# The query-side bias term of an attention exponent as a row factor from VectorE, in place of six matmuls into the scores

## The chip, the cores and the metric

The kernel runs on one core of a Trainium2 chip. The metric is the time of one execution on the device in microseconds (us); lower is better. Before the change it is 1219.61 us, the median of three runs (1218.94 to 1220.07). All arithmetic is float32; large products are made of three matmuls on split operands (a high part, a low part).

## The reference

64 graphs of 128 nodes with 256 features pass through four stages; after each stage the input is added and the rows are normalised (mean and variance over the features). Stage 0 (letter m) is a mean over neighbours, stage 2 (h) an attention with eight heads, stage 3 (k) a three-hop transition. The change is in stage 1 (a), which for each graph is

```
query = x @ Wq.T + bq          # x: 128 x 256
keyt  = x @ Wk.T + bk
value = x @ Wv.T + bv
weight = query @ keyt.T        # 128 x 128
weight = adj * exp(weight)
weight = weight / sum(weight, axis=2)
out = weight @ value
```

The kernel doesn't form query and key. With A = Wq.T Wk the exponent is x A x.T, plus a term of the key node alone (from bq), plus a term of the query node alone, r = x (Wq.T bk), plus the constant bq.bk. The sum in the denominator runs over the key nodes, so a factor that depends on the query node alone stands in numerator and denominator alike.

## The kernel before, in words

Two graphs form a pair, and the 32 pairs pass through the four stages as a software pipeline: step t works on stage m of pair t, a of pair t-1, h of pair t-2 and k of pair t-3. Of the 35 steps, 29 (t = 3 to 31) have all four stages; 28 of them are the body of a loop that every engine runs (`Fori(4, pairs)`). Below, a full step is called a pass. The work of each engine is written out by hand in one fixed order, and the stages are interleaved in it; an engine never takes an instruction ahead of an earlier one. Semaphores tie the engines together.

Names that matter here, all of one pair (two graphs side by side): `x1` is the input of stage a (128 nodes x 2 x 256), `x1T` and `xT_a_hi`, `xT_a_lo` its transpose and that transpose's two parts. Nodes lie on the partitions in `x1` and in the rows of the scores. The scores go into a PSUM bank called `a_S`: first six matmuls put r into it (`Wrow` with `xT_a`, three products for each of two halves of the features), then eight matmuls add `x1T` times `GT` (`GT` holds A x.T and the key term). ScalarE reads the bank through exp, with the constant as its bias, into `ae`; POOL multiplies by the adjacency into `ap`; ScalarE and POOL split `ap` into `aP_hi` and `aP_lo`; TensorE multiplies with the values, whose last column is ones, into the banks `a_PV0`, `a_PV1`, so that column 256 of the bank is the denominator. VectorE takes its reciprocal (`arden`, L1176) and makes `h_a` (L1179).

Work of other stages that stands beside it: on VectorE, behind `xT_a_lo` (L1099), come `ks` (two columns of a bank, L1107) and `diag` (two instructions, L1113), for which TensorE waits in the product `k_sj` (L640); later `ktr` (two instructions, L1163), for which TensorE waits in the transpose `k_T` (L689). On POOL stand, in this order: `exs`, `adjm_lo`, `mix`, `x1b` (L390 to L404), and after `ae` has come: `ap`, `aP_lo`, `x2b` (L409 to L416). After `h_a` VectorE makes `ky_lo` (L1187, L1189), which TensorE needs for the products `k_TT`.

Of the kernel before, what the change touches and what calls it, by code (L numbers as in the profile page):

```python
# [76 lines left out]
m_deg m_sum m_h m_mv m_ve m_rstd x1_made  # L77
a_p a_rden a_h a_mv a_ve a_rstd x2_made x1_bias
h_mrow h_m2 h_mneg h_ex h_sum h_mix h_nmx h_e h_r h_p
h_h h_mv h_ve h_rstd x3_made x2_bias  # L80
k_leaky k_e k_w k_den k_tr k_sum k_h k_mv k_ve k_rstd y_made
ident halves in_m in_p in_q in_a in_h in_k weights_mm weights_ev weights_hi weights_lo gate""".split()

WEIGHTS = {"m": 1, "v": 3, "a": 7, "h": 9, "k": 12}

# [15 lines left out]
def build(nc, x, xt, adj, adjt, mask, maskT, wm, wq, wk, wvT, bv, columns, wqkv, wout, bout, wkvT, kab, wk3, bk3, out):  # L103
# [6 lines left out]
    with ExitStack() as ctx:  # L110
# [17 lines left out]
        A = parts("A", C, D)  # L128
        Wrow = parts("Wrow", C, 128)
        Wv = parts("Wv", C, D)  # L130
# [36 lines left out]
        av = parts("av", G, D + 2)  # L167
        arden = sb("arden", G)

# [171 lines left out]
        def _(pool):  # L341
            pool.memset(ident[:], 0.0).then_inc(S["ident"], 1)
            pool.memset(minus_half[:], -0.5).then_inc(S["halves"], 1)
            pool.memset(ones[:], 1.0).then_inc(S["halves"], 1)
            pool.wait_ge(S["ident"], 1)
            pool.affine_select(out=ident[:], in_=ident[:], compare_op=ALU.not_equal, fill=1.0, base=0,
                               pattern=[[-1, 128]], channel_multiplier=1).then_inc(S["ident"], 1)
            pool.wait_ge(S["halves"], 2)

# [89 lines left out]
        def _(pe):  # L439
# [14 lines left out]
            def products_rows():  # L454

                pe.wait_ge(S["in_q"], 16 * loads["q"])
                for c in range(C):
                    for o in range(C):
                        pe.matmul(bank_rows[:, c * 128:(c + 1) * 128], wq_in[:, o, c * 128:(c + 1) * 128],
                                  bk_in[:, o].broadcast_to([128, 128]), start=o == 0, stop=o == C - 1)  # L460
                for c in range(C):
                    for o in range(C):
                        pe.matmul(bank_cols[:, c:c + 1], wk_in[:, o, c * 128:(c + 1) * 128], bq_in[:, o],
                                  start=o == 0, stop=o == C - 1)
                    for i, v in enumerate((awi_in, awj_in)):
# [12 lines left out]
            def step(t, stages, before):  # L478
# [163 lines left out]
                if "a" in stages:  # L642
                    claim("a_G")
                    weights("a")
                    pe.wait_ge(S["a_xlo"], made("a"))
                    for o in range(C):
# [15 lines left out]
                if "a" in stages:  # L662
                    claim("a_S")
                    b = bank_of("a_S")
                    for c in range(C):
                        product3(b[:, 0:G * N], part(Wrow, every, c), part(xT["a"], every, c), c == 0, False, True)
                    pe.wait_ge(S["a_xT_read"], made("a"))
                    pe.wait_ge(S["a_G_read"], made("a"))
                    for g in range(G):
                        for c in range(C):  # L670
                            mm = pe.matmul(b[:, g * N:(g + 1) * N], x1T[:, c, g * N:(g + 1) * N], GT[:, c, g * N:(g + 1) * N],
                                           start=False, stop=c == C - 1, skip_group_check=True)
                    mm.then_inc(S["a_S_made"], 1)
# [71 lines left out]
        def _(act):  # L745
# [8 lines left out]
            def weights_products():  # L754
                act.wait_ge(S["weights_mm"], 1)
                copy(A[0][:], chunks(bank_A)).then_inc(S["weights_hi"], 1)
                copy(Wrow[0][:], bank_rows[:, 0:D].rearrange("p (c n) -> p c n", c=C)).then_inc(S["weights_hi"], 1)
                for i in range(2):
                    copy(Wy2[0][:, :, D + i:D + i + 1], bank_cols[:, (1 + i) * C:(2 + i) * C].unsqueeze(2)).then_inc(S["weights_hi"], 1)

            def weights_values():
                act.wait_ge(S["in_a"], 16 * loads["a"])
                copy(Wv[0][:], wv_in).then_inc(S["weights_hi"], 1)
                act.wait_ge(S["halves"], 2)
                copy(av[0][:, :, D:D + 2], ones[:, 0:2 * G].rearrange("p (g n) -> p g n", g=G)).then_inc(S["weights_hi"], 1)
# [12 lines left out]
            def step(t, stages):  # L778
# [79 lines left out]
                if "a" in stages:  # L858
                    act.wait_ge(S["a_xlo"], made("a"))
                    if later("a"):  # L860
# [118 lines left out]
        def _(dve):  # L979
# [15 lines left out]
            def weights_products():  # L995
# [5 lines left out]
                lo(A, chunks(bank_A), every)  # L1001
                lo(Wrow, bank_rows[:, 0:D].rearrange("p (c n) -> p c n", c=C), every)
                for i in range(2):
# [24 lines left out]
            def step(t, stages):  # L1028
# [143 lines left out]
                if "a" in stages:  # L1172
                    dve.wait_ge(S["x1_bias"], made("a"))
                    for g in range(G):
                        dve.wait_ge(S[f"a_PV{g}_made"], made("a"))
                        dve.reciprocal(arden[:, g:g + 1], bank[BANK[f"a_PV{g}"]][:, D:D + 1]).then_inc(S["a_rden"], 1)  # L1176
                    for g in range(G):
                        dve.wait_ge(S["a_rden"], 2 * (made("a") - 1) + g + 1)
                        dve.scalar_tensor_tensor(out=hh["a"][:, g], in0=bank[BANK[f"a_PV{g}"]][:, 0:D], scalar=arden[:, g:g + 1],  # L1179
# [123 lines left out]
```

## Time and profile before

| what | value |
| --- | --- |
| median of three runs | 1219.61 us |
| profiled execution, span on the core | 1220.1 us (the page gives the span alone) |
| TensorE (PE) busy | 1125.6 us, 92% |
| VectorE (DVE) busy | 1079.9 us, 89% |
| ScalarE (ACT) busy | 687.0 us, 56% |
| POOL busy | 412.9 us, 34% |
| mean granted TensorE clock | 0.983 |

The page also prints the chain of work that ended last; its shares by engine are

```profile
PE 59%; DVE 31%; issue 7%; SPq 1%; ACT 1%; DVEq 1%; DMA 0%; POOL 0%; POOLq 0%; ACTq 0%
```

The chain is followed back from the last instruction, at each step to what released it. A busy share says how long an engine worked, not whether anything waited for it. Matmuls overlap, so the sum of their durations is larger than the time they take together. POOL's spans are rough. Times in rows are us from the start of the span; durations marked ns are means.

### The profile page before, as it was taken

The page shows a single profiled execution, that of the slowest core. Times are in us where ns is not written, and L with a number is a line of the kernel's source. Part 1 is how long each engine was busy: PE and PEld are TensorE (multiplying, and loading weights), DVE is VectorE, ACT ScalarE, POOL GpSimd, SP SyncE. Part 2 cuts the span into 40 slices and gives each one's busy share as a digit, 9 for nine tenths or more (in the row PEclk, how much of TensorE's full clock was granted, in tenths as well). Part 3 has the DMA queues.
Part 4 walks back from the last instruction along what each step waited for, and adds up shares of the span by engine and source line. Part 5 has one row for each costly group of instructions (what it writes and reads, how often), then busy time and mean ns, then how long its engine had stood idle before and what let it go on. Part 6 is the DMA issues. An engine that isn't in the chain of part 4 may idle for free.

```text
span 1220.1 us, 30887 instructions
## 1 busy us (share of the span) xinstructions
PE 1125.6 (92%) x9012; PEld 1022.8 (84%) x9012; DVE 1079.9 (89%) x4017; ACT 687.0 (56%) x2125; POOL 412.9 (34%) x648
## 2 busy tenths in 40 slices
PE   5799999999999999999999999999999999999885
PEld 4788888888888888888888888888888888888864
DVE  4589999999999999999999999999999999999874
ACT  3365665555565556566555556565656655555651
POOL 1232334342243333233434224333323343422320
PEclk8899999999999999999999999999999999999997
DMA  7011111111111111111111111111111111110000
GB/s 247 23 35 30 49 48 48 35 40 38 32 48 48 38 46 30 32 48 48 48 36 41 37 32 48 48 37 47 30 32 48 48 48 35 40 38 15 19 15 18
DMA packets 58280, 52.63 MB, mean 43 GB/s; under 512 B 13840, under 2 KB 53648, under 8 KB 58256
## 3 DMA queue, kind: packets, MB, share of 16 engines
q1 hardware_dynamic: 58256, 52.33, 14.6%
q8 instruction: 12, 0.20, 0.1%
q14 instruction: 12, 0.10, 0.0%
HBM read 43.92 MB, written 8.39 MB: 43 GB/s over the span
## 4 chain that ended last, share of the span: by engine, by line
PE 59%; DVE 31%; issue 7%; SPq 1%; ACT 1%; DVEq 1%; DMA 0%; POOL 0%; POOLq 0%; ACTq 0%
PE bank L442 14%; PE bank L443 14%; PE bank L444 14%; DVE work L1057 9%; DVE work L1071 5%; PE bank L567 5%; PE bank L553 5%; DVE ktr L1163 4%; PE bank L504 3%; PE bank L536 3%; DVE diag L1113 2%; DVE av_lo L1156 2%; DVE kw L1147 1%; DVE kw L1127 1%; SPq L246 1%
## 5 line engine op out<-in xcount | busy, mean ns | idle before, releaser
L747 ACT ACTIVATE work<-bank 128x512 f32<-128x512 f32 x320 | 177.4, 603 | 163.0 <-PE bank L444 161.0
L790 ACT ACTIVATE work<-work,hnmx 128x128 f32<-128x128 f32 x512 | 198.7, 393 | 95.3 <-DVE hnmx L1062 95.3
L1071 DVE SCALAR_TENSOR_TENSOR work<-work,hr,mix 128x128 f32<-128x128 f32 x512 | 163.0, 380 | 4.5
L442 PE MATMUL bank<-xT_h_hi,Wqkv_hi 128*128 128x256 f32 x512 | 144.8, 283 | 1.3 <-DVE xT_h_lo L1224 1.3
L443 PE MATMUL bank<-xT_h_lo,Wqkv_hi 128*128 128x256 f32 x512 | 144.4, 282 | 0.0
L444 PE MATMUL bank<-xT_h_hi,Wqkv_lo 128*128 128x256 f32 x512 | 144.3, 282 | 0.0
L1057 DVE CUSTOM_DVE_ANT_0 work<-bank,mneg 128x128 f32<-128x128 f32 x512 | 117.3, 284 | 3.1
L409 POOL TENSOR_TENSOR ap<-ae,adj1T 128x256 f32<-128x256 f32 x32 | 23.5, 735 | 240.6 <-ACT ae L890 240.6
L442 PEld LDWEIGHTS bank<-xT_h_hi,Wqkv_hi 128*128 128x128 f32 x512 | 97.6, 191 | 1.8 <-issue 1.0
L790 ACT ACTIVATION_READ_ACCUMULATOR work<-work,hnmx 128x1 f32 x512 | 97.9, 191 | 0.0
L443 PEld LDWEIGHTS bank<-xT_h_lo,Wqkv_hi 128*128 128x128 f32 x512 | 97.6, 191 | 0.0
L444 PEld LDWEIGHTS bank<-xT_h_hi,Wqkv_lo 128*128 128x128 f32 x512 | 97.5, 190 | 0.0
L442 PE MATMUL bank<-Wy_hi,xT_k_hi 128*128 128x258 f32 (+1 forms) x256 | 93.4, 365 | 3.1 <-DVE xT_k_lo L1085 1.5
L358 POOL TENSOR_SCALAR ve_h<-mv_h 128x2 f32<-128x2 f32 x32 | 7.3, 228 | 250.3 <-DVE mv_h L1045 250.3
L444 PE MATMUL bank<-Wy_hi,xT_k_lo 128*128 128x258 f32 (+1 forms) x256 | 88.3, 345 | 0.0
L443 PE MATMUL bank<-Wy_lo,xT_k_hi 128*128 128x258 f32 (+1 forms) x256 | 88.2, 345 | 0.0
L536 PE MATMUL bank<-work 64*128 64x128 f32 x1024 | 75.3, 287 | 3.4 <-DVE hmx L1057 3.4
L442 PE MATMUL bank<-Wo_hi,oT_hi 128*128 128x256 f32 x256 | 74.9, 293 | 0.0
L536 PEld LDWEIGHTS bank<-work 64*128 64x128 f32 x1024 | 63.0, 189 | 12.1 <-issue 3.9
L443 PE MATMUL bank<-Wo_lo,oT_hi 128*128 128x256 f32 x256 | 72.3, 282 | 0.0
L444 PE MATMUL bank<-Wo_hi,oT_lo 128*128 128x256 f32 x256 | 71.8, 280 | 0.0
L553 PE MATMUL bank<-identity,work 128*128 128x128 f32 x512 | 69.8, 276 | 1.1 <-DVE work L1071 1.1
(191 smaller groups left out, 3693.4 us busy)
## 6 DMA issues: line engine op xcount, KB each, us to landing
adj<-in_adj_rows SPq DMA_DIRECT2D x96, 128.0 KB, 2.1
x0T<-in_x_T SPq DMA_DIRECT2D x32, 256.0 KB, 2.8
x<-in_x SPq DMA_DIRECT2D x32, 256.0 KB, 2.7
out<-y SPq DMA_DIRECT2D x32, 256.0 KB, 2.2
adj0T<-in_adj_T SPq DMA_DIRECT2D x32, 128.0 KB, 2.1
adj1T<-in_adj_T SPq DMA_DIRECT2D x32, 128.0 KB, 2.1
work<-in_L_gnn_W_qkv SPq DMA_DIRECT2D x1, 1536.0 KB, 9.2
mrow<-in_nodemask SPq DMA_DIRECT2D x32, 32.0 KB, 2.5
```

The costliest lines, as they stand in the source:

```text
L442: pe.matmul(o, lhs[0], rhs[0], start=first, stop=False, skip_group_check=skip)
L443: pe.matmul(o, lhs[0], rhs[1], start=False, stop=False, skip_group_check=skip)
L444: return pe.matmul(o, lhs[1], rhs[0], start=False, stop=last, skip_group_check=skip)
L504: mm = pe.transpose(b[:, c, g], src[:, g, c * 128:(c + 1) * 128], ident[:])
L536: mm = pe.matmul(b[:, m * N:(m + 1) * N], qT[rows, m, g * N:(g + 1) * N], kT[rows, m, g * N:(g + 1) * N], start=True, stop=True)
L553: mm = pe.transpose(bank_of(name)[:, m * N:(m + 1) * N], hs[:, g, 4 * i + m], ident[:])
L567: mm = pe.matmul(b[64 * odd:64 * odd + 64, m * N:(m + 1) * N], hv[:, g, h * DH:(h + 1) * DH], pT[:, g, 4 * odd + m], start=True, stop=True)
L747: return act.activation(dst, src, ACT.Copy)
L790: act.activation(hs[:, g, h], hs[:, g, h], ACT.Exp, bias=hnmx[:, g, h:h + 1], scale=DH ** -0.5, accum_out=hden[:, g, h:h + 1]).then_inc(S[ ...
L1057: last = dve.tensor_tensor_reduce(hs[:, g, h], bank[BANK[f"h_S{g}{half}"]][:, m * N:(m + 1) * N], mneg[:, g], 1.0, -BIG, ALU.add, ALU.max, ...
L1071: last = dve.scalar_tensor_tensor(out=hs[:, g, h], in0=hs[:, g, h], scalar=hr[:, g, h:h + 1], in1=mix[:, g], op0=ALU.mult, op1=ALU.add)
L1163: dve.tensor_scalar(kt[:, g], kw[:, g], krden[:, g:g + 1], None, ALU.mult).then_inc(S["k_tr"], 1)
```

## The change

TensorE no longer puts r into the scores: the six matmuls and the weights `Wrow` are gone, and the bank starts with the product of `x1T` and `GT`. The row vector Wq.T bk is instead made once, spread over all partitions (`wrow_bc`). In each step VectorE makes r as a column with two `tensor_tensor_reduce` of 128 x 256 (`x1` times `wrow_bc`, summed), behind `xT_a_lo`. ScalarE makes `aer` = exp(r + constant), 128 x 2, behind `ae`, whose exp has no bias now. At the end VectorE multiplies the denominator by `aer`, takes the reciprocal and multiplies it by `aer` again, where it took the reciprocal alone. The order of all else stays.

```diff
@@ TensorE: once, then each step
-                for c in range(C):
-                    for o in range(C):
-                        pe.matmul(bank_rows[:, c * 128:(c + 1) * 128], wq_in[:, o, c * 128:(c + 1) * 128],
-                                  bk_in[:, o].broadcast_to([128, 128]), start=o == 0, stop=o == C - 1)
+                for o in range(C):
+                    pe.matmul(bank_rows[:, 0:D], bk_in[:, o].broadcast_to([128, 128]), wq_in[:, o], start=o == 0, stop=o == C - 1)
...
-                    for c in range(C):
-                        product3(b[:, 0:G * N], part(Wrow, every, c), part(xT["a"], every, c), c == 0, False, True)
                     pe.wait_ge(S["a_xT_read"], made("a"))
                     pe.wait_ge(S["a_G_read"], made("a"))
...
-                                           start=False, stop=c == C - 1, skip_group_check=True)
+                                           start=c == 0, stop=c == C - 1)
@@ ScalarE
-                    act.activation(ae[:], bank[BANK["a_S"]][:, 0:G * N].rearrange("p (g n) -> p g n", g=G), ACT.Exp,
-                                   bias=cq_col[:, 0:1]).then_inc(S["a_S_read"], 1)
+                    act.activation(ae[:], bank[BANK["a_S"]][:, 0:G * N].rearrange("p (g n) -> p g n", g=G), ACT.Exp).then_inc(S["a_S_read"], 1)
+                    act.wait_ge(S["a_xlo"], 3 * made("a"))
+                    if later("a"):
+                        act.wait_ge(S["a_rden"], 6 * (made("a") - 1))
+                    act.activation(aer[:], ar[:], ACT.Exp, bias=cq_col[:, 0:1]).then_inc(S["a_er"], 1)
@@ VectorE, behind xT_a_lo
+                    dve.wait_ge(S["x1_made"], 2 * made("a"))
+                    gate()
+                    for g in range(G):
+                        dve.tensor_tensor_reduce(aprod[:, g], x1[:, g], wrow_bc[:], 1.0, 0.0, ALU.mult, ALU.add, ar[:, g:g + 1]).then_inc(S["a_xlo"], 1)
@@ VectorE, ahead of h_a
+                    dve.wait_ge(S["a_er"], made("a"))
                     for g in range(G):
                         dve.wait_ge(S[f"a_PV{g}_made"], made("a"))
-                        dve.reciprocal(arden[:, g:g + 1], bank[BANK[f"a_PV{g}"]][:, D:D + 1]).then_inc(S["a_rden"], 1)
-                    for g in range(G):
-                        dve.wait_ge(S["a_rden"], 2 * (made("a") - 1) + g + 1)
+                        dve.tensor_tensor(aden[:, g:g + 1], bank[BANK[f"a_PV{g}"]][:, D:D + 1], aer[:, g:g + 1], ALU.mult).then_inc(S["a_rden"], 1)
+                    dve.wait_ge(S["a_rden"], 6 * (made("a") - 1) + 2)
+                    for g in range(G):
+                        dve.reciprocal(aden[:, g:g + 1], aden[:, g:g + 1]).then_inc(S["a_rden"], 1)
+                    dve.wait_ge(S["a_rden"], 6 * (made("a") - 1) + 4)
+                    for g in range(G):
+                        dve.tensor_tensor(arden[:, g:g + 1], aden[:, g:g + 1], aer[:, g:g + 1], ALU.mult).then_inc(S["a_rden"], 1)
+                    dve.wait_ge(S["a_rden"], 6 * made("a"))
```

On VectorE, in the loop's body, this stands from `xT_a_lo` to `diag` before the change:

```order
L1099 TENSOR_TENSOR xT_a_lo<-bank,xT_a_hi 128x512
L1106 ISA
L1107 COPY ks<-bank 128x2
L1106 REGISTER_ALU
L1107 COPY ks<-bank 128x2
L1113 TENSOR_SCALAR diag<-identity,ks 128x128 x2
```

And after it, at the same place (the line numbers shift by a few; `aprod` and `ar` are the products and the sums):

```order
L1100 TENSOR_TENSOR xT_a_lo<-bank,xT_a_hi 128x512
L1101 REGISTER_ALU
L1104 ISA aprod,ar<-x,wrow_bc 128x256
L1104 ISA ar 128x1
L1104 ISA aprod,ar<-x,wrow_bc 128x256
L1104 ISA ar 128x1
L1111 ISA
L1112 COPY ks<-bank 128x2
L1111 REGISTER_ALU
L1112 COPY ks<-bank 128x2
L1118 TENSOR_SCALAR diag<-identity,ks 128x128 x2
```

The two reductions stand ahead of `ks` and `diag`, in the stretch for whose end TensorE waits.

On TensorE, in the loop's body, the scores stood so before the change (Wrow is the row term, GT and x1T the rest):

```order
L442 MATMUL bank<-xT_a_hi,Wrow_hi 128x256
L443 MATMUL bank<-xT_a_lo,Wrow_hi 128x256
L444 MATMUL bank<-xT_a_hi,Wrow_lo 128x256
L442 MATMUL bank<-xT_a_hi,Wrow_hi 128x256
L443 MATMUL bank<-xT_a_lo,Wrow_hi 128x256
L444 MATMUL bank<-xT_a_hi,Wrow_lo 128x256
L671 MATMUL bank<-GT,x1T 128x128 x4
```

After it, at the same place, between the two halves of the products with `Wy`:

```order
L445 MATMUL bank<-Wy_hi,xT_k_lo 128x512
L443 MATMUL bank<-Wy_hi,xT_k_hi 128x512
L444 MATMUL bank<-Wy_lo,xT_k_hi 128x512
L445 MATMUL bank<-Wy_hi,xT_k_lo 128x512
L668 MATMUL bank<-GT,x1T 128x128 x4
L443 MATMUL bank<-Wy_hi,xT_k_hi 128x512
```

The six matmuls are gone, and nothing else moved past them.

## Rows read from the trace of the kernel before

**Rows 1.** Waits of TensorE: engine, line, waited for: us in total, times, longest.

```profile
PE bank L640 <- DVE diag L1113: 37.8, 32, 1.5
```

**Rows 2.** Timeline of TensorE in one pass: start, us, engine, line, operation.

```profile
640.08 0.28 PE L442 MATMUL bank<-xT_a_hi,Wrow_hi 128*128 128x256 f32 x1
...
640.80 1.06 PE L671 MATMUL bank<-GT,x1T 128*128 128x128 f32 x8
```

**Rows 3.** Timeline of VectorE in the same pass, up to `diag`.

```profile
629.24 0.69 DVE L1085 TENSOR_TENSOR xT_k_lo<-bank,xT_k_hi 128x512 fp32r<-128x512 f32 x1 [0.70 <-ACT xT_k_hi L747]
...
631.33 0.67 DVE L1099 TENSOR_TENSOR xT_a_lo<-bank,xT_a_hi 128x512 fp32r<-128x512 f32 x1
...
632.42 1.46 DVE L1113 TENSOR_SCALAR diag<-identity,ks 128x128 f32<-128x128 f32 x2
```

**Rows 4.** Timeline of POOL in the same stretch.

```profile
631.71 0.72 POOL L390 TENSOR_TENSOR exs<-ex,adj 128x256 f32<-128x256 f32 x1 [0.89 <-ACT ex L848]
632.39 0.73 POOL L393 TENSOR_TENSOR adjm_lo<-adj0T,adjm_hi 128x256 fp32r<-128x256 f32 x1
633.07 0.73 POOL L399 TENSOR_TENSOR mix<-exs,m 128x256 f32<-128x256 f32 x1
633.75 1.29 POOL L404 TENSOR_TENSOR x1b<-x,bv_bc 128x512 f32<-128x512 f32 x1
```

**Rows 5.** Timeline of VectorE and POOL later in the pass, around `ktr`.

```profile
642.34 1.13 DVE L1071 SCALAR_TENSOR_TENSOR work<-work,hr,mix 128x128 f32<-128x128 f32 x2
...
642.58 0.73 POOL L409 TENSOR_TENSOR ap<-ae,adj1T 128x256 f32<-128x256 f32 x1 [7.54 <-ACT ae L890]
644.28 0.74 POOL L411 TENSOR_TENSOR aP_lo<-ap,aP_hi 128x256 fp32r<-128x256 f32 x1 [0.97 <-ACT aP_hi L747]
644.98 1.29 POOL L416 TENSOR_TENSOR x2b<-x,bout_bc 128x512 f32<-128x512 f32 x1
...
644.52 1.83 DVE L1163 TENSOR_SCALAR ktr<-kw,krden 128x128 f32<-128x128 f32 x2
```

**Rows 6.** One tile's instructions: ns min/median/max, first and last start.

```profile
L1163 DVE TENSOR_SCALAR ktr<-kw,krden x64: 280/662/1325, 103.6 to 1208.0; 128x128 f32<-128x128 f32 x64
...
L1057 DVE CUSTOM_DVE_ANT_0 work<-bank,mneg x4: 273/278/278, 634.5 to 635.1; 128x128 f32<-128x128 f32 x4
...
L390 POOL TENSOR_TENSOR exs<-ex,adj x32: 725/727/1282, 59.1 to 1170.7; 128x256 f32<-128x256 f32 x32
```

**Rows 7.** Groups by line: count, busy us, mean ns of one, idle before them.

```profile
L1147 DVE CUSTOM_DVE_ANT_0 kw<-kz,adj 128x128 f32<-128x128 f32 x64 | 16.1, 289 | 3.3 <-ACT kz L876 0.7
...
L989 DVE TENSOR_TENSOR Wy_lo<-bank,Wy_hi 128x2 fp32r<-128x2 f32 x2 | 0.2, 150 | 0.0
...
L747 ACT ACTIVATE Wy_hi<-bank 128x2 fp32r<-128x2 f32 x2 | 0.2, 178 | 0.0
```

**Rows 8.** Timeline of ScalarE around `ae`.

```profile
641.37 0.40 ACT L790 ACTIVATE work<-work,hnmx 128x128 f32<-128x128 f32 x1
...
641.89 0.47 ACT L890 ACTIVATE ae<-bank,cq_col 128x256 f32<-128x256 f32 x1
```

**Rows 9.** Timeline of TensorE and VectorE from `k_T` to `k_TT`.

```profile
646.50 0.30 PE L689 MATMUL bank<-identity,ktr 128*128 128x128 f32 x1 [0.44 <-DVE ktr L1163]
...
649.12 0.23 DVE L1176 RECIPROCAL arden<-bank 128x1 f32<-128x1 f32 x2
649.32 0.88 DVE L1179 SCALAR_TENSOR_TENSOR h_a<-bank,arden,x1b 128x256 f32<-128x256 f32 x2
...
651.18 0.40 DVE L1187 TENSOR_TENSOR ky_lo<-bank,ky_hi 128x256 fp32r<-128x256 f32 x1
...
652.06 0.39 PE L442 MATMUL bank<-ky_hi,kT__hi 128*128 128x256 f32 x1
```

**Rows 10.** Start of the program: a TensorE wait, and busy time with granted clock (PEclk, ahead of DMA).

```profile
43.64 0.66 PE L504 MATMUL bank<-identity,x 128*128 128x128 f32 x4 [2.69 <-DVE x L1038]
...
45.00:55.00 10.00, 9.30 (x53) 9.09 (x53) 5.07 (x15) 2.80 (x5) 4.29 (x7) 0.67 0.14 43
```

More of the change, by code:

```diff
@@ L77 @@
 m_deg m_sum m_h m_mv m_ve m_rstd x1_made
-a_p a_rden a_h a_mv a_ve a_rstd x2_made x1_bias
+a_er a_p a_rden a_h a_mv a_ve a_rstd x2_made x1_bias
 h_mrow h_m2 h_mneg h_ex h_sum h_mix h_nmx h_e h_r h_p
@@ L81 @@
 k_leaky k_e k_w k_den k_tr k_sum k_h k_mv k_ve k_rstd y_made
-ident halves in_m in_p in_q in_a in_h in_k weights_mm weights_ev weights_hi weights_lo gate""".split()
-WEIGHTS = {"m": 1, "v": 3, "a": 7, "h": 9, "k": 12}
+ident in_m in_p in_q in_a in_h in_k weights_mm weights_ev weights_hi weights_lo gate""".split()
+WEIGHTS = {"m": 1, "v": 3, "a": 6, "h": 8, "k": 11}
 def former(product, stages, before):
@@ L128, in build @@
         A = parts("A", C, D)
-        Wrow = parts("Wrow", C, 128)
+        wrow_bc = sb("wrow_bc", D)
         Wv = parts("Wv", C, D)
@@ L167, in build @@
         av = parts("av", G, D + 2)
-        arden = sb("arden", G)
+        arden, ar, aer, aden = (sb(n, G) for n in "arden ar aer aden".split())
+        aprod = sb("aprod", G, D)
         mrow8, mcol8 = sb("mrow8", G, N, dt=U8), sb("mcol8", G, dt=U8)
@@ L342, in _ @@
             pool.memset(ident[:], 0.0).then_inc(S["ident"], 1)
-            pool.memset(minus_half[:], -0.5).then_inc(S["halves"], 1)
-            pool.memset(ones[:], 1.0).then_inc(S["halves"], 1)
-            pool.wait_ge(S["ident"], 1)
+            pool.memset(minus_half[:], -0.5).then_inc(S["ident"], 1)
+            pool.memset(ones[:], 1.0).then_inc(S["ident"], 1)
+            pool.wait_ge(S["ident"], 3)
             pool.affine_select(out=ident[:], in_=ident[:], compare_op=ALU.not_equal, fill=1.0, base=0,
                                pattern=[[-1, 128]], channel_multiplier=1).then_inc(S["ident"], 1)
-            pool.wait_ge(S["halves"], 2)
+            pool.wait_ge(S["ident"], 4)
             def gate():
@@ L644, in step @@
                     weights("a")
-                    pe.wait_ge(S["a_xlo"], made("a"))
+                    pe.wait_ge(S["a_xlo"], 3 * (made("a") - 1) + 1)
                     for o in range(C):
@@ L756, in weights_products @@
                 copy(A[0][:], chunks(bank_A)).then_inc(S["weights_hi"], 1)
-                copy(Wrow[0][:], bank_rows[:, 0:D].rearrange("p (c n) -> p c n", c=C)).then_inc(S["weights_hi"], 1)
                 for i in range(2):
@@ L763, in weights_values @@
                 copy(Wv[0][:], wv_in).then_inc(S["weights_hi"], 1)
-                act.wait_ge(S["halves"], 2)
+                act.wait_ge(S["ident"], 4)
                 copy(av[0][:, :, D:D + 2], ones[:, 0:2 * G].rearrange("p (g n) -> p g n", g=G)).then_inc(S["weights_hi"], 1)
@@ L858, in step @@
                 if "a" in stages:
-                    act.wait_ge(S["a_xlo"], made("a"))
+                    act.wait_ge(S["a_xlo"], 3 * (made("a") - 1) + 1)
                     if later("a"):
@@ L1001, in weights_products @@
                 lo(A, chunks(bank_A), every)
-                lo(Wrow, bank_rows[:, 0:D].rearrange("p (c n) -> p c n", c=C), every)
+                dve.tensor_copy(wrow_bc[:], bank_rows[:, 0:D]).then_inc(S["weights_lo"], 1)
                 for i in range(2):
@@ L1080, in step @@
                     normalize("m", x1, "x1_made")
+                    if later("a"):
+                        dve.wait_ge(S["a_er"], made("a") - 1)
                 if isinstance(t, int) and t == 1:
```

## The prediction

> **What bounds the kernel now.** I read the list of TensorE's waits first, then the timelines of one full pass engine by engine, because busy shares (TensorE 92%, VectorE 89%) leave open which of the two waits for the other. TensorE has one large wait per pass: for `diag`, 32 times, 37.8 us in all, so 1.18 us each [rows 1]; and a second, smaller one for `ktr`, 0.44 us [rows 9]. Between the two waits, and from the second to the next pass, it works without a break. So a pass has two halves. From `xT_k_lo`, which itself waits 0.70 us for what TensorE hands over, to `ktr` the last to arrive is VectorE [rows 3, 5]; from `k_T` to the hand-over it is TensorE. All that the change removes on TensorE, and most of what it adds on VectorE, lies in the first half, the one that VectorE sets.
>
> The reader should see a second thing in rows 3 to 5: what VectorE waits for there is often POOL. The second `diag` ends at 633.88, 0.81 us after POOL began `mix` (633.07) [rows 3, 4]. The second `ktr` ends at 646.35, 1.37 us after POOL began `x2b` (644.98) [rows 5]. Undisturbed such an instruction takes 0.28 us (the minimum of `ktr`, whose maximum is 1.325) [rows 6]. So it began its own work 0.53 us into a POOL instruction of 256 columns and 1.09 us into one of 512, both times some 0.2 us before the end that the row prints for POOL. The operation at L1071, with its inputs in SBUF, ends 0.89 us after `ap` began [rows 5]: the same wait. The reductions at L1057, one of whose inputs lies in PSUM, run in 0.273 to 0.278 us each right beside `x1b` [rows 4, 6]: no wait. And POOL can lose too: `exs` takes 0.727 us as a median and once 1.282 [rows 6].
>
> **The change part by part.**
>
> *Six matmuls gone.* They occupy TensorE from 640.08 to 640.80, 0.72 us a pass [rows 2], not the 6 x 0.28 that their durations add up to, since matmuls overlap. They lie between the two waits. Removed, they lengthen the wait for `ktr` and end nothing earlier: 0. Bounds: 0 and -0.72 us a pass, the latter if TensorE set this half; 1.18 us of waiting says that it doesn't.
>
> *Two reductions on VectorE behind `xT_a_lo`.* One of 128 columns takes 0.29 us with both inputs in SBUF [rows 7]; 256 columns against 512 differ by 0.67 - 0.40 = 0.27 us on this engine [rows 3, 9], so 128 more cost 0.14 and one reduction takes about 0.42 us; the next can be issued 0.35 behind it. Were nothing in the way, the two would delay `ks` and `diag` by 0.7 us. But `x1` and `wrow_bc` both lie in SBUF, and POOL runs `exs`, `adjm_lo`, `mix`, `x1b` back to back there [rows 4]. I take them to wait as `diag` and L1071 do:
> - The first is issued at about 631.93 (the end of `xT_a_lo`, 632.00, less the overlap of two VectorE instructions), inside `exs`. It begins at 631.71 + 0.53 = 632.24 and ends at 632.66. `adjm_lo`, due at 632.39, is held back for about 0.12, to 632.51.
> - The second, issued inside `adjm_lo`, begins at 632.51 + 0.53 = 633.04 and ends at 633.46. `mix` (0.68 behind `adjm_lo`, so due at 633.19) is held to about 633.31.
> - `ks` follows at 633.4 to 633.6; one small instruction takes about 0.15 [rows 7]. The first `diag` waits for `mix`: 633.31 + 0.53 + 0.28 = 634.12. `x1b` begins 0.68 behind `mix`, at 633.99.
> - The second `diag`, which used to slip in behind `mix`, now stands behind `x1b`: 633.99 + 1.09 + 0.28 = 635.36.
>
> That is 1.48 us later than 633.88. Bounds: if the reductions don't wait for POOL they are over at 632.70, `ks` at about 632.9, and the first `diag` is issued just as `adjm_lo` lets go (632.39 + 0.53 = 632.92); then both `diag` end where they did, and the term is 0, since their old wait for POOL covers the added 0.7. It can't be below 0: work is only added ahead of `diag`. Above, a `diag` missing one more gap has nothing left to wait for. I take 1.48, by the nearest rows with two SBUF inputs (L1071).
>
> The Trainium skill, page "SBUF — State Buffer", section "Who interferes with whom", states the same for this operand pattern: a VectorE instruction with two SBUF inputs contends with a GpSimd instruction that reads SBUF, and whichever comes first holds the shared ports for its whole instruction. By that rule the term is 1.48; L1057, with one input in PSUM and undisturbed, agrees with it [rows 6]. By the nearest row of the same operation (L1057 again, no wait) the term would be 0. No run here yet shows this reduction with two SBUF inputs beside POOL: L1147 runs in the 7.54 us in which POOL idles ahead of `ap` [rows 5].
>
> *`aer` on ScalarE.* 128 x 2; such an instruction takes 0.178 us [rows 7], and less than that of the engine's time, as instructions overlap. It delays the last group of exps, `aP_hi`, POOL's `aP_lo` and `x2b`, and with `x2b` the end of `ktr`, by 0 to 0.18 us. Against it, `ae` now begins earlier: it began at 641.89, 0.03 behind the end of the score matmuls (641.86), while ScalarE's previous exp ended at 641.77 [rows 2, 8]; with six matmuls fewer it can begin 0.12 earlier. Together 0, bounds -0.1 and +0.1. If `aP_lo` slipped by over 0.24 us (644.28 to 644.52, where `ktr` is issued) [rows 5], the first `ktr` would pass ahead of it; see the rivals.
>
> *Denominator.* Two reciprocals before, from 649.12 to `h_a` at 649.32: 0.20 us [rows 9]. After: three pairs of small instructions, each pair waiting for the one ahead: 0.23 us a pair [rows 9] and some 0.04 for the hand-over, 0.81 in all, so 0.6 more. All behind it on VectorE is later by that. `ky_lo` ends at 651.58 and would end at 652.19; TensorE's `k_TT` begins at 652.06 and sees VectorE's result 0.15 after its end (646.35 to 646.50), so it begins at 652.34: 0.28, say 0.25 us on the half that TensorE sets. The remaining 0.35 vanishes before the next pass, where VectorE waits 0.70 us for TensorE at `xT_k_lo`. Bounds: 0 (the small instructions overlap more) and 0.6.
>
> *TensorE's clock.* At the start of the program TensorE waited 2.69 us, and in the stretch from 45 to 55 the granted clock is 0.67 on average, so partly at 1.2 GHz, though TensorE was busy by then [rows 10]. The new wait for `diag` is 1.18 + 1.48 = 2.66 us. If the clock falls behind some of these waits, the work up to `k_T` slows, and there it has the wait for `ktr` as cover, 0.44 + 0.72 + what the lower clock eats. I put it between 0 (never) and 0.5 us a pass and take 0.15.
>
> *Startup.* One ScalarE copy of 256 columns less, the rest equal: under 0.5 us once; taken as 0.
>
> Sum: 29 full passes x (1.48 + 0.25 + 0.15) = 54.5 us. The three passes without all stages have fewer POOL instructions beside the reductions and change by at most 1 us each; 0.5 together. +55 us. The profiled execution has a span of 1220.1, 0.5 above the median, so profile and runs can be taken as one: 1219.6 + 55 = 1275 us. Its own range, from 29 x 1.5 to 29 x 2.4 us, is 1263 to 1289.
>
> **The rivals.**
> - *The reductions aren't held by POOL.* For it: L1057, the same operation, isn't [rows 6]. Against: its first input is in PSUM. Then 29 x 0.25 = 7 to 8 us, 1227; the wait of TensorE for `diag` stays 1.2.
> - *VectorE keeps the ports between its two reductions.* Then only the first waits (0.31); both end by 633.01, `adjm_lo` is pushed to about 632.86, the second `diag` ends 0.46 later than now: 29 x (0.46 + 0.25) = 21, 1240. For it: `exs` was held to 1.282 once [rows 6]. Against: in rows 3 and 4 POOL's next instruction always comes in between two `diag`.
> - *`ktr` slips ahead of `aP_lo`.* If ScalarE is later by 0.24 us relative to VectorE, the second `ktr` waits for `aP_lo` in place of `x2b` and ends some 0.85 earlier: 29 x (1.73 - 0.85) = 26, 1246.
> - *Faster: TensorE sets the first half after all.* Its six matmuls then pay 0.72 us a pass, 32 x 0.72 = 23: 1197, or 1204 with the denominator's 0.25. It decides if `diag` is ready when TensorE reaches `k_sj`, so if the 1.18 us of waiting is not VectorE's lateness. Against it stand 32 such waits of 32 [rows 1]. That the six matmuls stay is no rival: the order shows them gone.
>
> **How the numbers follow.** Forecast 0.69, not held 0.13, one wait only 0.08, `ktr` slips 0.05, faster 0.05. 0.2% is 2.4 us, about what a measurement of this kernel can tell from no change. Slower by more holds in all but the last case and a small part of the second (a denominator that costs nothing): slower 0.91, same 0.03, faster 0.06. The range leaves out the faster case and the far end of the clock term: 1226 to 1290.
>
> **What would show it.** Right: the wait for `diag` grows to about 2.7 us a pass; the second `diag` lasts about 1.3 us and ends 0.1 behind `x1b`; the first reduction lasts over 0.6 and the second over 0.8 us; `adjm_lo` or `mix` last longer than 0.73; a new wait of TensorE for `ky_lo` of some 0.25; the score matmuls are 0.72 earlier against `diag` and the wait for `ktr` longer. Wrong: reductions of 0.42 us each and a `diag` that ends where it did (rival one); the wait for `diag` unchanged and a shorter pass (faster); a `ktr` that lasts 0.28 (slip). A granted clock well below 0.98 over the loop would make the clock term the larger one.

## The result and the profile after

The changed kernel takes 1283.27 us (median of four runs, 1281.84 to 1286.34) against 1219.74 us for the kernel before in the same session (1218.94 to 1220.07): a ratio of 1.0523, 95% interval 1.0511 to 1.0536. It is 63.5 us slower; 55 were forecast, and 1275 us. The profiled execution has a span of 1282.0 us (before: 1220.1).

The list of TensorE's waits comes first again (us in total, times, longest):

```profile
PE bank L639 <- DVE diag L1118: 84.1, 32, 2.8
...
PE bank L686 <- DVE ktr L1168: 3.5, 2, 2.4
```

The wait for `diag` went from 1.18 to 2.63 us a pass [rows 1]; the one for `ktr` [rows 9] is all but gone. The rest of the page shows it from outside. The busy shares hardly moved, while VectorE's busy time rose by 60 us (1079.9 before): in it stand the reductions themselves and also their waits, since an instruction that waits for POOL counts as busy, as the rows below show. TensorE's busy time rose too, from 1125.6 us, although it has six matmuls fewer per pass.

```profile
PE 1153.0 (90%) x8816; PEld 1050.4 (82%) x8816; DVE 1140.2 (89%) x4273; ACT 695.1 (54%) x2156; POOL 427.0 (33%) x648
...
DVE 43%; PE 42%; issue 9%; ACT 2%; SPq 1%; DVEq 1%; DMA 0%; POOL 0%; ACTq 0%; POOLq 0%
```

The second line is the chain that ended last, by engine; VectorE had 31% of it before. Now the place itself: the timeline of VectorE (start, us, line, operation), and that of POOL in the same stretch.

```profile
661.98 0.67 DVE L1100 TENSOR_TENSOR xT_a_lo<-bank,xT_a_hi 128x512 fp32r<-128x512 f32 x1
662.57 0.80 DVE L1104 CUSTOM_DVE_ANT_0 aprod<-x,wrow_bc 128x256 f32<-128x256 f32 x1
...
663.30 0.93 DVE L1104 CUSTOM_DVE_ANT_0 aprod<-x,wrow_bc 128x256 f32<-128x256 f32 x1
...
664.16 0.21 DVE L1112 COPY ks<-bank 128x2 f32<-128x2 f32 x2
664.41 1.70 DVE L1118 TENSOR_SCALAR diag<-identity,ks 128x128 f32<-128x128 f32 x2
```

```profile
662.36 0.73 POOL L391 TENSOR_TENSOR exs<-ex,adj 128x256 f32<-128x256 f32 x1 [0.89 <-ACT ex L844]
663.04 0.90 POOL L394 TENSOR_TENSOR adjm_lo<-adj0T,adjm_hi 128x256 fp32r<-128x256 f32 x1
663.91 0.90 POOL L400 TENSOR_TENSOR mix<-exs,m 128x256 f32<-128x256 f32 x1
664.77 1.26 POOL L405 TENSOR_TENSOR x1b<-x,bv_bc 128x512 f32<-128x512 f32 x1
```

This is what rows 3 and 4 have become. The reductions last 0.80 and 0.93 us instead of 0.42; `adjm_lo` and `mix` last 0.90 instead of 0.73, so each engine gives way to the other in turn. `ks` is late, the first `diag` slips in behind `mix`, and the second ends at 664.41 + 1.70 = 666.11, 0.08 us behind the end of `x1b` (666.03). Counted from the start of `xT_a_lo` that is 4.13 us, against 2.55 before.

The second reading is TensorE and its clock: its row behind the wait, then windows of the same pass (busy us and count of PE, PEld, DVE, ACT, POOL, then the granted clock as a share of 2.4 GHz, DMA share, GB/s).

```profile
666.26 1.06 PE L639 MATMUL bank<-diag,ones 128*128 128x128 f32 x4 [2.76 <-DVE diag L1118]
```

```profile
664.00:666.20 2.20, 0.00 (x0) 0.00 (x0) 2.16 (x7) 0.00 (x0) 2.03 (x2) 1.00 0.62 120
666.20:669.60 3.40, 3.34 (x16) 3.35 (x16) 3.33 (x23) 1.65 (x8) 0.00 (x0) 0.53 0.12 45
669.60:673.00 3.40, 3.40 (x33) 2.99 (x32) 3.10 (x20) 3.04 (x12) 0.00 (x0) 0.97 0.00 0
```

TensorE sits idle while the clock is still granted in full, and when it goes on the clock is 0.53, nearly the lower of its two levels (1.2 GHz). The same matmul, the last of twelve with A, here and in the kernel before:

```profile
669.46 0.41 PE L445 MATMUL bank<-xT_a_hi,A_lo 128*128 128x256 f32 x1
```

```profile
635.84 0.28 PE L444 MATMUL bank<-xT_a_hi,A_lo 128*128 128x256 f32 x1
```

The twelve take 2.90 us together where they took 1.65. A lower clock comes back in all 29 full passes (0.50 to 0.69 over the 3.4 us behind the wait, against 1.00 in every full pass of the kernel before), but its cost is uneven. In 23 of them `k_T` follows 12.7 to 12.9 us behind `diag`; in the other six, one in five or so, it is 14.0 to 14.1, and there the clock is low for longer:

```profile
742.20:745.60 3.40, 3.38 (x16) 3.40 (x16) 3.33 (x23) 1.65 (x8) 0.00 (x0) 0.50 0.12 46
745.60:749.00 3.40, 3.40 (x25) 2.95 (x25) 2.18 (x13) 2.67 (x11) 0.00 (x0) 0.60 0.00 0
```

The mean over the span fell from 0.983 to 0.937.

### The profile page after: what moved, and what is told of

Read it like the earlier page. It is cut to its first block, busy times and chain, and to the rows that moved or that the text cites. A ratio compares the mean times of both kernels' runs of the same rounds, so it can differ in the third digit from the quotient of the medians.

```text
span 1282.0 us, 30960 instructions
## 1 busy us (share of the span) xinstructions
PE 1153.0 (90%) x8816; PEld 1050.4 (82%) x8816; DVE 1140.2 (89%) x4273; ACT 695.1 (54%) x2156; POOL 427.0 (33%) x648
## 4 chain that ended last, share of the span: by engine, by line
DVE 43%; PE 42%; issue 9%; ACT 2%; SPq 1%; DVEq 1%; DMA 0%; POOL 0%; ACTq 0%; POOLq 0%
PE bank L443 13%; PE bank L444 12%; PE bank L445 12%; DVE work L1070 11%; DVE work L1056 7%; DVE diag L1118 3%; DVE aprod L1104 2%; PE bank L503 2%; DVE xT_m_lo L1089 2%; DVE h_a L1191 2%; ACT xT_k_hi L744 1%; DVE stats_a L1195 1%; DVE av_lo L1161 1%; DVE hr L1067 1%; PE bank L566 1%
## 5 line engine op out<-in xcount | busy, mean ns | idle before, releaser
L1070 DVE SCALAR_TENSOR_TENSOR work<-work,hr,mix 128x128 f32<-128x128 f32 x512 | 196.8, 446 | 4.5
L639 PE MATMUL bank<-diag,ones 128*128 128x128 f32 x128 | 30.6, 380 | 84.1 <-DVE diag L1118 84.1
L639 PEld LDWEIGHTS bank<-diag,ones 128*128 128x128 f32 x128 | 23.5, 259 | 89.4 <-issue 89.4
L535 PE MATMUL bank<-work 64*128 64x128 f32 x1024 | 88.9, 322 | 4.5 <-DVE hmx L1056 4.5
L535 PEld LDWEIGHTS bank<-work 64*128 64x128 f32 x1024 | 75.4, 222 | 15.2 <-issue 10.1
```

The source lines that it names most:

```text
L535: mm = pe.matmul(b[:, m * N:(m + 1) * N], qT[rows, m, g * N:(g + 1) * N], kT[rows, m, g * N:(g + 1) * N], start=True, stop=True)
L639: mm = pe.matmul(bank_of("k_sj")[:, g * N:(g + 1) * N], ones[:], diag[:, g], start=True, stop=True)
L1070: last = dve.scalar_tensor_tensor(out=hs[:, g, h], in0=hs[:, g, h], scalar=hr[:, g, h:h + 1], in1=mix[:, g], op0=ALU.mult, op1=ALU.add)
```

## The experiments

The theory: the two reductions have two SBUF inputs and wait for POOL; that, and not their own length, moves `diag`, and the longer wait costs clock on top. The rivals: VectorE's own added work; TensorE as the bound of the first half; and for the part beyond `diag`, a cause other than the clock.

One table serves all runs. It is worked out from the starts and ends of rows, as a mean over 27 full passes of each profiled execution, in us: from the start of `xT_a_lo` to the end of the second `diag`; from there to TensorE's `k_T`; from `k_T` to the next `xT_k_lo`; the whole pass (the missing 1.9 to 2.1 us is from `xT_k_lo` to `xT_a_lo`). The time is the median of the runs.

| kernel | to `diag` | to `k_T` | to `xT_k_lo` | pass | time |
| --- | --- | --- | --- | --- | --- |
| before | 2.55 | 12.62 | 18.78 | 36.04 | 1219.7 |
| after | 4.13 | 13.08 | 18.94 | 38.23 | 1283.3 |
| reductions early | 2.52 | 12.56 | 19.10 | 36.11 | 1223.8 |
| before + reductions | 4.16 | 13.15 | 18.67 | 38.03 | 1291.6 |
| before, no six matmuls | 2.55 | 12.47 | 18.78 | 35.89 | 1215.4 |
| after + 10 idle matmuls | 4.15 | 12.56 | 18.92 | 37.71 | 1272.3 |
| after + 20 idle matmuls | 4.15 | 13.67 | 18.93 | 38.84 | 1309.2 |
| after, POOL behind `diag` | 2.01 | 13.07 | 18.92 | 36.09 | 1221.4 |
| same, old denominator | 2.01 | 13.08 | 18.76 | 35.95 | 1216.5 |
| before, POOL held, `x2b` behind `ktr` | 1.57 | 12.00 | 19.76 | 35.42 | 1202.1 |
| early, POOL held, `x2b` behind `ktr` | 1.70 | 12.05 | 20.14 | 35.82 | 1213.1 |
| before, POOL held, `x2b` behind `work` | 1.57 | 12.04 | 18.72 | 34.42 | 1168.0 |
| early, POOL held, `x2b` behind `work` | 1.70 | 12.05 | 20.03 | 35.72 | 1206.2 |
| after, POOL held, `x2b` behind `work` | 2.01 | 12.06 | 19.79 | 35.95 | 1214.1 |

**POOL held back: the test of the wait.** VectorE's order stays as in the changed kernel; on POOL:

```diff
+                    if "k" in stages:
+                        pool.wait_ge(S["k_diag"], made("k"))
                     pool.wait_ge(S["h_ex"], made("h"))
...
                     pool.tensor_tensor(exs[:], ex[:], adj2[:], ALU.add).then_inc(S["h_sum"], 1)
```

> The changed kernel, VectorE's instructions and their order untouched; POOL alone waits for diag before it begins exs, adjm_lo, mix and x1b, so that it runs nothing beside the two reductions and diag. Theory (they are held by POOL): the reductions last about 0.42 us each, diag 0.28, and the second diag ends some 0.5 us earlier than in the kernel before (2.0 to 2.1 us behind the start of xT_a_lo, against 2.55 there and 4.13 in the changed kernel): 1283 - 29 x (2.1 + 0.4 of the clock) = 1210 to 1215 us, below the kernel before. Rival (VectorE's own work or the reduction's own length): the reductions stay at 0.80 and 0.93 us, and at most the wait for x1b goes, 1240 or more.

Measured: 1221.44 us, ratio 1.0017 [1.0006, 1.0028]. The two tiles over the whole run (ns min/median/max):

```profile
L1106 DVE CUSTOM_DVE_ANT_0 aprod<-x,wrow_bc x64: 413/418/771, 27.3 to 1135.8; 128x256 f32<-128x256 f32 x64
...
L1120 DVE TENSOR_SCALAR diag<-identity,ks x64: 279/284/288, 89.8 to 1201.9; 128x128 f32<-128x128 f32 x64
```

against these of the changed kernel:

```profile
L1104 DVE CUSTOM_DVE_ANT_0 aprod<-x,wrow_bc x64: 416/825/958, 27.6 to 1198.2; 128x256 f32<-128x256 f32 x64
...
L1118 DVE TENSOR_SCALAR diag<-identity,ks x64: 275/485/1300, 91.1 to 1265.4; 128x128 f32<-128x128 f32 x64
```

With POOL silent a reduction takes 0.418 us (0.42 had been estimated), and `diag` ends 2.01 us behind the start of `xT_a_lo`, 0.54 sooner than in the kernel before, though 0.77 us of work stands ahead of it. So VectorE's own work is not what the change costs: the waits for POOL are. The Trainium skill, page "SBUF — State Buffer", section "Who interferes with whom", states that a VectorE instruction with two SBUF inputs contends with a GpSimd instruction that reads SBUF; for this operation the run agrees, 418 ns alone and 825 beside POOL.

The time missed its expectation by 6 us, and the table says where: `k_T` comes 13.07 us behind `diag` and not 12.62, as `ktr` still waits for `x2b` and `x2b` is later. The row of `diag` on VectorE, and those of POOL later in the pass:

```profile
667.38 0.48 DVE L1120 TENSOR_SCALAR diag<-identity,ks 128x128 f32<-128x128 f32 x2
...
676.86 0.74 POOL L412 TENSOR_TENSOR ap<-ae,adj1T 128x256 f32<-128x256 f32 x1 [5.55 <-ACT ae L888]
678.75 0.74 POOL L414 TENSOR_TENSOR aP_lo<-ap,aP_hi 128x256 fp32r<-128x256 f32 x1 [1.15 <-ACT aP_hi L746]
679.44 1.27 POOL L419 TENSOR_TENSOR x2b<-x,bout_bc 128x512 f32<-128x512 f32 x1
```

The wait between `ap` and `aP_lo` is 1.15 us where it was 0.97 [rows 5], as it is in the changed kernel: this is `aer`, which ScalarE now does ahead of the last exps (0.286 us). And `ap` begins 9.00 us behind the end of `diag` (667.86) where it was 8.70 [rows 3, 5]. That is a new wait for POOL, made by the hold: `mix` now runs beside `hnmx` (a `tensor_scalar` of 4 columns, the scaled row maxima for ScalarE's exps), which takes 0.69 us; the kernel before has 0.17 there.

```profile
669.40 0.69 DVE L1063 TENSOR_SCALAR hnmx<-hmx 128x4 f32<-128x4 f32 x1
...
669.33 0.74 POOL L402 TENSOR_TENSOR mix<-exs,m 128x256 f32<-128x256 f32 x1
```

```profile
635.42 0.17 DVE L1062 TENSOR_SCALAR hnmx<-hmx 128x4 f32<-128x4 f32 x1
```

The exps wait for `hnmx` and then run without a break up to `ae`, so `ae`, `x2b`, `ktr` and `k_T` are all later by it: `k_T` comes 0.51 us later behind `diag` than in the next experiment (13.07 against 12.56), where POOL isn't held. Every kernel below in which POOL is held behind `diag` has this `hnmx`, 0.67 to 0.68 us as a mean.

**The reductions elsewhere.** Right behind `x1`, where VectorE waits for `xT_k_hi` and POOL runs nothing with two SBUF inputs:

```diff
                     normalize("m", x1, "x1_made")
...
+                    dve.wait_ge(S["x1_made"], 4 * (made("a") - 1) + 2)
...
+                    for g in range(G):
+                        dve.tensor_tensor_reduce(aprod[:, g], x1[:, g], wrow_bc[:], ...)
...
-                    for g in range(G):
-                        dve.tensor_tensor_reduce(aprod[:, g], x1[:, g], wrow_bc[:], ...)
```

> The two reductions stand right behind x1 on VectorE, where it waits 0.70 us a pass for xT_k_hi anyway and POOL runs no instruction with two SBUF inputs. Theory (held by POOL): each lasts about 0.42 us, the wait for diag is back at 1.2 to 1.4 us a pass, the granted clock at about 0.98, and only the denominator is left: 1226 to 1236 us. Rival (what costs is VectorE's own added work, wherever it stands): 0.77 us of it less 0.70 of idle time would bring it as low, so the place tells only together with the kernel that holds POOL back; but then the two would last as long here as in the changed kernel, 0.80 and 0.93 us.

Measured: 1223.76 us, 1.0029 [1.0017, 1.0042]; the wait for `diag` fell below that of the kernel before [rows 1], and the reductions last as long as when POOL is silent:

```profile
PE bank L639 <- DVE diag L1120: 32.9, 32, 1.5
```

```profile
L1089 DVE CUSTOM_DVE_ANT_0 aprod<-x,wrow_bc x64: 419/424/461, 24.6 to 1133.3; 128x256 f32<-128x256 f32 x64
```

That is 2 us less than the least that was expected. The same work, done some 3 us earlier in the pass, costs 4 us and not 63.

**The reductions alone.** The kernel before, six matmuls and old denominator kept, plus only the two reductions behind `xT_a_lo`, their result unused.

> The kernel before, six matmuls and all, plus the two reductions alone behind xT_a_lo (their result is not used). Theory: the whole chain comes with them, second diag behind x1b, +1.5 us a pass, wait for diag about 2.7 us, and the clock falls there too: 1270 to 1280 us, against 1283 for the whole change. Rival (VectorE's own work of 0.77 us, unheld): 1219.7 + 0 to 29 x 0.7 = 1220 to 1240.

Measured: 1291.57 us, 1.0606 [1.0553, 1.0660]. In the table `diag` comes 1.61 us later, so the chain is the reductions' alone; the other parts add nothing to it. The expectation was too low, and the four runs say why. They took 1278.8, 1286.3, 1296.9 and 1299.6 us with a mean granted clock of 0.961, 0.950, 0.932 and 0.931: the lower the clock, the longer the run. In the profiled one (the first) 15 of the 27 passes have `k_T` 12.64 us behind `diag`, as in the kernel before, and the others 13.4 to 14.7. Two windows of 40 us:

```profile
400.00:440.00 40.00, 36.79 (x297) 33.46 (x296) 37.38 (x143) 23.52 (x78) 13.85 (x20) 1.00 0.12 37
...
1000.00:1040.00 40.00, 37.23 (x292) 34.24 (x288) 34.90 (x132) 21.73 (x67) 13.96 (x22) 0.91 0.12 39
```

The wait for `diag` is there in all passes alike, and the clock falls behind some of them only. What decides it stays open. In three of the passes at low clock `k_T` is 14.6 to 14.7 us behind `diag`, in the others 13.4 to 13.6, where the changed kernel has 14.0 to 14.1 and 12.7 to 12.9. That would fit the six matmuls that this kernel keeps (0.72 us): where the clock is low, TensorE is the one that is late.

**No six matmuls, nothing in their place** (the row term is left out).

```diff
-                    for c in range(C):
-                        product3(b[:, 0:G * N], part(Wrow, every, c), part(xT["a"], every, c), c == 0, False, True)
...
-                                           start=False, stop=c == C - 1, skip_group_check=True)
+                                           start=c == 0, stop=c == C - 1)
```

> The kernel before without the six matmuls; the row term is left out and nothing takes its place. Theory: they lie in the half that VectorE sets, so nothing or up to 0.12 us a pass (ae begins earlier): 1216 to 1220 us, with the wait for ktr longer by about 0.7 us. Rival (TensorE sets the first half): 0.72 us x 32 = 23 less, 1197.

Measured: 1215.38 us, 0.9960 [0.9946, 0.9974], 4.4 us less; the pass 36.04 - 35.89 = 0.15 shorter, all of it in the stretch from `diag` to `k_T`. About that much, 0.12 us, `ae` was expected to begin earlier. The rival's 23 us are not there. What the matmuls leave shows as waiting for `ktr`, here and then in the kernel before:

```profile
PE bank L640 <- DVE diag L1111: 37.8, 32, 1.5
PE bank L687 <- DVE ktr L1161: 33.1, 31, 2.4
```

```profile
PE bank L689 <- DVE ktr L1163: 15.8, 31, 1.8
```

That is 0.56 us a pass more, which with the 0.15 makes the 0.72 that they took.

So in the best case, with a row factor that costs nothing, this change could have won 4.4 us.

**TensorE kept busy: the test of the clock.** In the changed kernel, ahead of the wait for `diag`:

```diff
+                    for _ in range(20):
+                        pe.matmul(bank_of("k_sj")[:, 256:384], ones[:], ident[:], start=True, stop=True)
                     pe.wait_ge(S["k_diag"], made("k"))
```

> The changed kernel with 20 matmuls of 128 columns without use (some 2.6 us) ahead of TensorE's wait for diag, so that it is busy in most of that wait. Theory: the granted clock no longer falls behind the wait, and the pass loses the 0.4 us by which TensorE's half was longer: about 1272 us, clock 0.98. Rival (the clock costs nothing, 0.4 us has another cause): 1283 or, if the matmuls end later than diag, more.

Measured: 1309.20 us, 1.0734 [1.0716, 1.0752], clock 0.988. The clock came back, but each of these matmuls shows as two records, 1280 in all for 32 passes, and they ended behind `diag`; the run doesn't tell the two apart. With 10 of them:

> The changed kernel with 10 matmuls without use ahead of TensorE's wait for diag, 20 having taken some 4.5 us and ended behind diag. Theory: these end about 0.3 us ahead of diag, the clock stays at about 0.98, and TensorE's half is no longer stretched: 1283 - 29 x (0.4 to 0.6) = 1265 to 1272 us. Rival (the clock costs nothing): 1283.

Measured: 1272.28 us, 1.0436 [1.0419, 1.0454]. Span and mean granted clock of the changed kernel:

```profile
core 0: 1282.0 us, clock 0.937
```

and of this one:

```profile
core 0: 1269.5 us, clock 0.984
```

Work without use makes the kernel 11.0 us faster by the medians. `diag` ends where it did (4.15), and `k_T` follows 12.56 us behind it, not 13.08. The lower clock thus costs 11.0 / 29 = 0.38 us a pass by the medians, 0.52 by the passes of the two profiles.

**The denominator.** The kernel with POOL held, and the two plain reciprocals of before in place of the three pairs (the row factor is then left out).

> The changed kernel with POOL held behind diag, as in the first of these, and the denominator made as in the kernel before, by two plain reciprocals, so that the row factor is left out. Forecast of the denominator's term: 0.25 us a pass, 29 x 0.25 = 7 less: 1221.4 - 7 = about 1214 us; by the traces so far (k_T to the next xT_k_lo 0.15 longer) about 1217. Rival (it costs nothing): 1221.

Measured: 1216.45 us, 0.9961 [0.9946, 0.9975], 5.0 less than with the pairs; from `k_T` to `xT_k_lo` 0.16 less, and the pass 0.14. In the changed kernel the wait that the pairs make is this (PEld is TensorE's weight load):

```profile
PEld bank L443 <- DVE ky_lo L1199: 10.3, 31, 0.8
```

0.33 us a pass, of which 0.16 reaches the end of the stretch.

**What POOL costs the kernel before.** If POOL holds VectorE up, the kernel before pays as well, in `diag` and `ktr` [rows 3, 5]. Both holds in it, `exs` behind `diag` as above, and:

```diff
+                    if "k" in stages:
+                        pool.wait_ge(S["k_tr"], 2 * made("k"))
...
                     pool.tensor_tensor(x2b[:], x2[:], bout_bc ...)
```

> The kernel before, with POOL held in two places: exs, adjm_lo, mix and x1b behind diag, and x2b behind ktr. If POOL's instructions set the end of diag and ktr there too, as the rows of the kernel before were read: diag 0.9 us earlier, ktr up to 1.0 earlier, of which TensorE lets through 0.4 or so: 29 x (0.9 to 1.3) less, 1182 to 1194 us. Rival (TensorE is as late by itself): 1215 to 1220.

Measured: 1202.09 us, 0.9853 [0.9837, 0.9870], 8 us above the expectation. `diag` is 0.98 us earlier and `ktr` no longer waits for `x2b`, but the stretch behind `k_T` is 0.98 longer: `x2b` now runs into the third group of `work` and `mix`, four instructions of 0.34 us that took 2.17 together (1.14 where nothing holds them), and transposes wait for them.

```profile
633.50 2.17 DVE L1075 SCALAR_TENSOR_TENSOR work<-work,hr,mix 128x128 f32<-128x128 f32 x4
...
633.46 1.27 POOL L420 TENSOR_TENSOR x2b<-x,bout_bc 128x512 f32<-128x512 f32 x1 [0.36 <-DVE ktr L1167]
```

So `x2b` was moved once more, behind all four groups (this wait stands in place of the one for `k_tr`):

```diff
+                    pool.wait_ge(S["h_p"], 4 * made("h"))
...
                     pool.tensor_tensor(x2b[:], x2[:], bout_bc ...)
```

> The kernel before with exs, adjm_lo, mix and x1b behind diag as before, but x2b held until VectorE has done all four groups of work and mix (L1075), since behind ktr it held up the third of them for 1.0 us and the transposes that wait for it. Theory: k_T to k_TT goes from 3.37 back to 2.39 us, the pass from 35.43 to about 34.5: 1202 - 29 x 0.95 = about 1174 us. Rival (the last to arrive there is TensorE itself): 1202.

Measured: **1167.98 us, 0.9574 [0.9558, 0.9590]**: faster than both kernels, by two waits on POOL, with all of the kernel before kept. The expected 1174 was 6 too many. Its chain that ended last is TensorE's nearly alone, and the wait for `diag` is 0.2 us a pass:

```profile
PE 92%; DVE 4%; issue 1%; ACT 1%; DMA 1%; SPq 0%; POOL 0%; DVEq 0%; POOLq 0%; ACTq 0%
```

```profile
PE bank L643 <- DVE diag L1116: 7.0, 32, 1.3
```

**The change with the same holds.** First the reductions behind `x1`, with `x2b` behind `ktr` and then behind `work`; last the reductions where the change has them.

> Reductions right behind x1 as in the kernel of that name, with the two holds of POOL: the change with every collision with POOL taken away. Theory: as the kernel before with the same holds, less up to 0.7 us a pass where TensorE has become the bound there (six matmuls fewer), plus 0.25 for the denominator: 1175 to 1195 us. Rival (no collision, or TensorE as late by itself): 1220.

> The change with its reductions right behind x1, with the same two holds of POOL. If TensorE has become the bound of the first half in the kernel before with these holds, its six matmuls are worth up to 0.72 us a pass here, less 0.2 to 0.3 for the denominator: up to 29 x 0.5 = 15 us below that kernel, about 1160 to 1170 us. Rival (VectorE still sets it): 5 to 10 us above that kernel, 1180 to 1185.

> The change as it stands (reductions behind xT_a_lo) with the same two holds of POOL. Against the kernel of the reductions behind x1 with these holds it pays the two reductions of 0.42 us on VectorE where they delay diag, 0.3 to 0.5 us a pass by the ends of diag in the earlier runs (2.01 against 1.69 us): 9 to 15 us more than that kernel, about 1172 to 1182. Rival (TensorE is the bound there): the same time as that kernel.

Measured: 1213.13 us, 0.9953 [0.9936, 0.9970]; 1206.17, 0.9888 [0.9871, 0.9904]; 1214.13, 0.9954 [0.9937, 0.9970]. All three missed their expectation by 18 us or more. The first meets the collision just shown (`k_T` to `xT_k_lo` 20.14). In the other two the second hold, which suits the kernel before, drops `x2b` onto what the change has added. Rows of the second, VectorE and then POOL:

```profile
604.28 0.23 DVE L1190 RECIPROCAL aden<-aden 128x1 f32<-128x1 f32 x2
604.54 1.15 DVE L1193 TENSOR_TENSOR arden<-aden,aer 128x1 f32<-128x1 f32 x2
605.73 0.88 DVE L1196 SCALAR_TENSOR_TENSOR h_a<-bank,arden,x1b 128x256 f32<-128x256 f32 x2
...
604.33 1.27 POOL L420 TENSOR_TENSOR x2b<-x,bout_bc 128x512 f32<-128x512 f32 x1 [3.36 <-DVE work L1073]
```

The pair that makes `arden` has two SBUF inputs of one column. It takes 1.15 us where a pair undisturbed takes 0.23, and ends 0.09 us behind `x2b`. Behind it `h_a`, `ky_lo` and TensorE are late: the table's third column is 1.3 us longer than in the kernel before with these holds. The hoped-for gain of the six matmuls isn't there either: by the table, from `xT_k_lo` to `k_T` the second kernel takes 15.69 us (35.72 - 20.03) and the kernel before with these holds 15.70, and in the second TensorE waits 0.64 us a pass for `ktr`, where the other has next to no such wait (1.9 us in all):

```profile
PE bank L689 <- DVE ktr L1173: 19.8, 31, 1.5
```

So in that half the rival holds: VectorE still sets it, `hnmx` beside `mix` included. A further hold, of `x2b` behind `arden`, wasn't tried, nor one that spares `hnmx`; whether the change would then beat 1168 us stays open.

## Why the prediction came out as it did

- *What bounds the kernel: right.* VectorE sets the half up to `ktr`, TensorE the other. Without the six matmuls the kernel gains 4.4 us, not 23: the reading from 32 waits of 32 [rows 1] held. Their removal was put at 0 and the 0.12 us of `ae` under `aer`; the two together measured 0.15.
- *The reductions: right in mechanism, 0.10 us short in size.* Both waited, `adjm_lo` and `mix` were held, `diag` came behind `x1b`. 1.58 us a pass against 1.48. The 0.10 is POOL's part: `adjm_lo` and `mix` each lost 0.17 us (0.90 - 0.73), 0.34 together, where the working carried 0.24 up to `mix`. The choice between 1.48, by L1071, and 0, by the same operation at L1057, was the one on which the forecast hung. The number of inputs in SBUF was the right guide, and the kind of operation the wrong one.
- *`aer` and the earlier `ae`: 0 forecast, 0.06 us won at full clock.* The instruction takes 0.286 us where 0.178 was estimated, and `aP_lo` waits 0.18 longer for it, the far end of what was put down (0 to 0.18). Against it stands the 0.15 of the six matmuls. Where the clock is full and POOL isn't held (reductions early, 10 idle matmuls), `k_T` comes 12.56 us behind `diag`, against 12.62 before: inside the bounds of 0.1.
- *The denominator: 0.25 forecast, 0.14 to 0.17 measured* (0.14 by the passes, 5.0 / 29 = 0.17 by the medians). TensorE does wait for `ky_lo`, 0.33 us a pass, but half of that is absorbed before the next `xT_k_lo`.
- *The clock: the term that was mis-sized.* 0.15 was taken between bounds of 0 and 0.5, without a row for the choice; it is 0.38 to 0.52, at or over the upper bound. The lower clock came in every pass and not in some, and it ate the whole cover at `k_T` that the working had set against it: the wait for `ktr` that should have grown is gone.
- *The sign that pointed the wrong way.* A `ktr` of 0.28 us was to mean that it had slipped ahead of `aP_lo` and so ended some 0.85 us earlier, with a time of 1246 us. It has slipped: its median is 0.275 us, against 0.662 [rows 6]. Not ScalarE's lateness did it but TensorE's, whose slow clock delays the scores, `ae` and so `aP_lo`; and as TensorE reaches `k_T` 1.5 us behind `ktr`, nothing is saved. With the clock back (10 idle matmuls) `ktr` is at a median of 0.587 again and the last to arrive.

Per full pass the pieces are 1.58 (`diag`) + 0.46 (`k_T`) + 0.16 (denominator) = 2.20, against the forecast 1.48 + 0.15 + 0.25 = 1.88. Over 29 passes that is 64 and 54.5 us; measured 63.5. (0.46 is the clock's 0.52 less the 0.06 won.) What the reductions were put too low, 0.10, and the denominator too high, 0.09, cancel, and that is luck; the 0.31 left is the clock's, 9 us in all.

## What to carry to other kernels

Before work is moved from one engine to another, look at which engine is waited for in that stretch; here the relief went to an engine that waited there anyway, for 4.4 us at best. Then look at what POOL runs in the same microseconds: a VectorE instruction with both inputs in SBUF, however small, can cost what POOL's instruction costs, and so can a `tensor_scalar` with its one tensor there (`diag`: 0.28 us alone, up to 1.30; `hnmx`: 0.17 and 0.69). Two waits, by which POOL begins five instructions later, beside VectorE work that they hold up less, were worth 52 us, where the best edit of the arithmetic was worth 4.

## What the runs showed of the hardware that was not expected

- A `tensor_tensor` of one column with two SBUF inputs waits as a large one does: the `arden` pair took 1.15 us beside `x2b` and 0.23 without.
- The wait goes both ways: POOL's instructions of 0.73 us took 0.90 when VectorE's reduction stood between them. With the reductions early, POOL's `mneg` (one SBUF input) has a median of 1.537 us against 1.074 before.
- The granted clock fell in every full pass of the changed kernel behind a wait of 2.7 to 2.8 us, and with the reductions alone, where the wait totals the same (84.6 us in 32 waits), in 12 of 27 passes of one run; the runs of that kernel lie 18 us and more apart, in the order of their clocks.
- A hold that frees one instruction can catch another: POOL held behind `diag` lets `diag` take 0.28 us, and makes `hnmx`, four columns wide, take 0.69.
- Ten matmuls without use ahead of a wait saved 11 us; twenty, which ended behind what was waited for, cost 26.
